# Two semaphore sets in turn, loads awaited by each engine, and the output stored by batch in a twelve-stage transformer kernel

### What does this kernel compute?

```python
x = _layernorm(x + _L0_attn_ref(x, ...))      # stage 0
x = _layernorm(x + _L0_xattn_ref(x, ctx, ...)) # stage 1
x = _layernorm(x + _L0_ffn_ref(x, ...))        # stage 2
...                                            # L1: scan, cross attention, product-key FFN
...                                            # L2: delta-rule heads, convolved attention, experts
x = _layernorm(x + _L3_attn_ref(x, ...))       # stage 9
x = _layernorm(x + _L3_xattn_ref(x, ctx, ctx, mask, ...)) # stage 10
x = _layernorm(x + _L3_ffn_ref(x, ...))        # stage 11
return x
```

### Which lines change?

Semaphores come from two sets of 70 fixed numbers. A part takes the set whose turn it is and, as it begins, GpSimd zeroes the used numbers of the other set with one range instruction; there is no barrier behind it. Parts in a loop zero their own set as a range at the end of the body and keep a barrier. Blocks outside loops end without GpSimd's drain, and some GpSimd streams end with a wait for their own last instruction. The weights of the next stage are issued outside blocks, and each engine waits for this stage's weights itself. ctxT has a semaphore of its own, awaited ahead of stage 1, and is issued last; the order of the other first loads is changed. The last part stores each batch as soon as it is normalised, and leaves out the transposes into XT. In self attention without convolution the scores of the next batch are issued at the end of an iteration, ahead of the transpose of x, and no longer behind it.

```diff
+class SemaphoreSets:
+    def __init__(self, nc):
+        free = [nc.alloc_semaphore(name=f"set{i}") for i in range(2 * SET)]
+        self.numbers = [[h.num for h in free[i * SET:(i + 1) * SET]] for i in range(2)]
...
+    def zero(self, nc, i):
+        if self.used[i]:
+            first = self.numbers[i][0]
+            nc.gpsimd.sem_clear(range(first, first + self.used[i]))
+            self.used[i] = 0
...
-def stage_sems(nc, names):
+def stage_sems(nc, names, looped=False):
+    sets = SETS[-1]
+    mine, other = sets.turn, 1 - sets.turn
+    if not looped:
+        sets.zero(nc, other)
     with ExitStack() as ctx:
-        handles = {n: ctx.enter_context(nc.semaphore(n)) for n in names}
+        handles = {n: ctx.enter_context(nc.semaphore(n, num=sets.numbers[mine][i])) for i, n in enumerate(names)}
         yield namedtuple("Semaphores", handles)(**handles)
-        for h in handles.values():
-            nc.gpsimd.sem_clear(h)
-        nc.all_engine_barrier()
+    sets.used[mine] = len(names)
+    if looped:
+        sets.zero(nc, mine)
+        nc.all_engine_barrier(sem_only=True)
+    else:
+        sets.turn = other
...
# in every part outside loops
-        with stage_sems(nc, sems + NORM_SEMS) as s, nc.Block() as block:
+        with stage_sems(nc, sems + NORM_SEMS) as s, nc.Block(no_gpsimd_drain=True) as block:
...
# self_heads, TensorE's order
                 for j in range(B + 2):
-                    if j < B:
+                    if j == 0 or conv and j < B:
                         scores(j)
...
+                    if not conv and j + 1 < B:
+                        scores(j + 1)
...
# experts_tail, the last part
+                @block.sync
+                def _(sp):
+                    for j in range(B):
+                        sp.wait_ge(s.xnew_ready, j + 1)
+                        sp.dma_start(out[j], wide.xnew[:, j, :]).then_inc(st.x_out, 16)
+                    sp.wait_ge(st.x_out, 16 * B)
...
# program
             def _(sp):
+                sp.dma_start(st.XT[:], dram["x_features"]).then_inc(start_loaded, 16)
+                sp.dma_start(packs[stages[0]], dram[f"pack{stages[0]}"]).then_inc(pack_loaded[stages[0]], 16)
+                sp.dma_start(st.tables[:], dram["tables"]).then_inc(start_loaded, 16)
                 sp.dma_start(st.X[:], dram["x_tokens"]).then_inc(start_loaded, 16)
...
-                sp.dma_start(st.ctxT[:], dram["ctx_features"]).then_inc(start_loaded, 16)
-                sp.wait_ge(start_loaded, 64)
+                sp.dma_start(st.ctxT[:], dram["ctx_features"]).then_inc(ctx_loaded, 16)
+                sp.wait_ge(start_loaded, 48)
...
         for n, i in enumerate(stages):
-            with nc.Block() as block:
-                @block.sync
-                def _(sp, n=n, i=i):
-                    if n + 1 < len(stages):
-                        nxt = stages[n + 1]
-                        sp.dma_start(packs[nxt], dram[f"pack{nxt}"]).then_inc(pack_loaded[nxt], 16)
-                    sp.wait_ge(pack_loaded[i], 16)
+            if n + 1 < len(stages):
+                nxt = stages[n + 1]
+                nc.sync.dma_start(packs[nxt], dram[f"pack{nxt}"]).then_inc(pack_loaded[nxt], 16)
+            for eng in (nc.tensor, nc.vector, nc.scalar, nc.gpsimd):
+                eng.wait_ge(pack_loaded[i], 16)
+                if n == min(1, len(stages) - 1):
+                    eng.wait_ge(ctx_loaded, 16)
...
             STAGES[i](nc, st, dram)
-        with nc.Block() as block:
-            @block.sync
-            def _(sp):
-                sp.dma_start(out.rearrange("b t d -> t b d"), st.X[:]).then_inc(x_out, 16)
-                sp.wait_ge(x_out, 16)
```

More of the change, by code:

```diff
@@ L47, in turns_of @@
             yield turn
-@contextmanager
-def stage_sems(nc, names):
+SET, LAST = 70, 11
+class SemaphoreSets:
+    def __init__(self, nc):
+        free = [nc.alloc_semaphore(name=f"set{i}") for i in range(2 * SET)]
+        self.numbers = [[h.num for h in free[i * SET:(i + 1) * SET]] for i in range(2)]
+        for h in free:
+            nc.release_semaphore(h)
+        self.turn = 0
+        self.used = [0, 0]
+    def zero(self, nc, i):
[3 more added lines that the diff above has]
+            self.used[i] = 0
+SETS = []
+@contextmanager
+def stage_sems(nc, names, looped=False):
[3 more added lines that the diff above has]
+        sets.zero(nc, other)
+    assert len(names) <= SET, len(names)
     with ExitStack() as ctx:
-        handles = {n: ctx.enter_context(nc.semaphore(n)) for n in names}
+        handles = {n: ctx.enter_context(nc.semaphore(n, num=sets.numbers[mine][i])) for i, n in enumerate(names)}
         yield namedtuple("Semaphores", handles)(**handles)
-        for h in handles.values():
-            nc.gpsimd.sem_clear(h)
-        nc.all_engine_barrier()
+    sets.used[mine] = len(names)
[4 more added lines that the diff above has]
+        sets.turn = other
 NORM_SEMS = ["y_ready", "resid_ready", "stats_ready", "meanvar_ready", "vareps_ready", "rstd_ready",
@@ L244, in attention @@
         rk_sb = sb("rk_sb", [P, 2, nf, nk]) if rope else None
-        with stage_sems(nc, ["buffers_cleared"]) as s, nc.Block() as block:
+        with stage_sems(nc, ["buffers_cleared"]) as s, nc.Block(no_gpsimd_drain=True) as block:
             @block.gpsimd
@@ L253, in _ @@
                     pool.memset(sm[:], 0.0).then_inc(s.buffers_cleared, 1)
+                pool.wait_ge(s.buffers_cleared, 3 if conv else 2)
         sems = ["xcur_ready", "ctx_ready", "kern_ready", "side_ready", "side_copied0", "side_copied1", "q_rotated", "k_rotated", "rope_step",
@@ L258, in attention @@
                 "pool_tap", "rows_dve", "summed", "x_summed", "bias_added"]
-        with turns_of(nc, B // per_turn) as turn, stage_sems(nc, sems + NORM_SEMS) as s, nc.Block() as block:
+        with turns_of(nc, B // per_turn) as turn, stage_sems(nc, sems + NORM_SEMS, looped=B > per_turn) as s, nc.Block(no_gpsimd_drain=True) as block:
             batch = lambda j: turn * per_turn + j
@@ L377, in _ @@
                                 pool.tensor_tensor(x_b(j), norm.resid[:, j, :], x_b(j), ALU.add).then_inc(s.x_summed, 1)
+                                if j == per_turn - 1:
+                                    pool.wait_ge(s.x_summed, j + 1)
                         if kind == "norm" and not inner:
                             store_pool(pool, norm, s, x_b(j), j)
+                            if j == per_turn - 1:
+                                pool.wait_ge(s.x_stored, per_turn)
                     if n == -1:
@@ L1909, in l0_ffn @@
                              "vareps_done", "rstd_done", "norm_done", "affine_done", "absmax_ready", "gmax_ready",
-                             "g_step", "xq_done", "wq_step"]) as s, nc.Block() as block:
+                             "g_step", "xq_done", "wq_step"]) as s, nc.Block(no_gpsimd_drain=True) as block:
             @block.gpsimd
@@ L1970, in l0_ffn @@
         wide = all_batches(nc, ctx, st, "l0f")
-        with stage_sems(nc, ["xq_turned", "xqT_ready"] + NORM_SEMS) as s, nc.Block() as block:
+        with stage_sems(nc, ["xq_turned", "xqT_ready"] + NORM_SEMS) as s, nc.Block(no_gpsimd_drain=True) as block:
             @block.gpsimd
@@ L2040, in l1_attn @@
                                  "xdbl_done", "dt_ready", "v_done", "abs_done", "exp_done", "log_done", "sp_step",
-                                 "delta_done", "a_done", "a_negative"]) as s, nc.Block() as block:
+                                 "delta_done", "a_done", "a_negative"]) as s, nc.Block(no_gpsimd_drain=True) as block:
                 @block.gpsimd
@@ L2046, in _ @@
                     pool.tensor_scalar(st.w["m_alog"], st.w["m_alog"], -1.0, None, ALU.mult).then_inc(s.a_negative, 1)
+                    pool.wait_ge(s.a_negative, 1)
                 @block.tensor
@@ L2160, in l1_attn @@
             with stage_sems(nc, ["rows_stored", "dx_ready", "da_ready", "da_reset", "dbx_ready", "scan_done",
-                                 "zc_dve", "zc_pool", "sum_done", "skip_done", "tile_done"] + row_sems) as s, nc.Block() as block:
+                                 "zc_dve", "zc_pool", "sum_done", "skip_done", "tile_done"] + row_sems) as s, nc.Block(no_gpsimd_drain=True) as block:
                 rows_loaded = [s.rows_loaded0, s.rows_loaded1, s.rows_loaded2, s.rows_loaded3]
@@ L2264, in l1_attn @@
         wide = all_batches(nc, ctx, st, "l1a")
-        with stage_sems(nc, NORM_SEMS) as s, nc.Block() as block:
+        with stage_sems(nc, NORM_SEMS) as s, nc.Block(no_gpsimd_drain=True) as block:
             @block.gpsimd
@@ L2408, in experts @@
                 "y_done", "y_copied"]
-        with stage_sems(nc, sems) as s, nc.Block() as block:
+        with stage_sems(nc, sems) as s, nc.Block(no_gpsimd_drain=True) as block:
             weights_loaded, gates_loaded = [s.weights_loaded0, s.weights_loaded1], [s.gates_loaded0, s.gates_loaded1]
@@ L2620, in _, with experts_tail @@
```

(78 more changed lines are left out.)

### What does the profiler show before the change?

How to read it: one execution, slowest core, us unless ns; L and a number is a source line. 1 busy time by engine, 2 the same in 40 slices (tenths; PEclk the granted TensorE clock), 3 DMA queues, 4 the chain that set the end, 5 groups by cost and what they waited for, 6 DMA issues and landing times. The chain is left out here.

```text
span 2838.3 us, 44441 instructions
## 1 busy us (share of the span) xinstructions
PE 2356.7 (83%) x15408; PEld 1882.4 (66%) x15408; DVE 1539.9 (54%) x3310; ACT 1141.0 (40%) x3119; POOL 516.4 (18%) x715
## 2 busy tenths in 40 slices
PE   5799574669999965969877787979996999699997
PEld 3566341237777755869766335869995566599997
DVE  2566648984444432755555553545654556455555
ACT  3556344543343422623210323533332366455553
POOL 0110017971000022300133111000003322100000
PEclk8699788899999987979888888979996899699998
DMA  2000012210000024224200003412210000133331
GB/s 101 9 1 2 31 61 73 70 45 30 1 1 1 1 67 124 56 85 152 81 25 16 1 0 95 129 61 95 90 51 25 11 8 4 62 106 105 106 109 53
DMA packets 57458, 152.20 MB, mean 54 GB/s; under 512 B 16913, under 2 KB 31861, under 8 KB 55234
## 3 DMA queue, kind: packets, MB, share of 16 engines
q1 hardware_dynamic: 57286, 149.99, 17.0%
HBM read 138.48 MB, written 11.50 MB: 53 GB/s over the span
## 5 line engine op out<-in xcount | busy, mean ns | idle before, releaser
L2262 PE MATMUL ps<-l1a_zc,tables_sb 128*128 128x400 f32 x256 | 106.9, 549 | 98.4 <-POOL l1a_zc L2191 61.8
L2262 PEld LDWEIGHTS ps<-l1a_zc,tables_sb 128*128 128x128 f32 x256 | 46.4, 199 | 159.0 <-POOL l1a_zc L2191 90.2
L1760 ACT ACTIVATE l1x_probs<-ps,l1x_nmax 100x361 f32<-100x361 f32 x128 | 70.7, 557 | 189.7 <-DVE l1x_nmax L1842 189.7
L2202 POOL TENSOR_TENSOR l1a_dbx<-l1a_dx,l1a_rows 128x400 f32<-128x400 f32 x128 | 130.2, 1053 | 7.1 <-DMA l1a_rows<-l1a_rows_spilled 5.0
L2610 DVE TENSOR_TENSOR l3f_act_out<-l3f_act_out,l3f_gates 128x800 f32<-128x800 f32 x80 | 79.4, 992 | 82.1 <-ACT l3f_act_out L2566 82.1
L2614 DVE TENSOR_TENSOR l3f_hg_low<-l3f_act_out,l3f_hg_high 128x800 fp32r<-128x800 f32 x80 | 79.5, 993 | 62.9 <-ACT l3f_hg_high L2572 62.9
L2454 PE MATMUL ps<-l3f_x_high,l3f_w_high 128*128 128x400 f32 x320 | 111.4, 348 | 0.0
L2453 PE MATMUL ps<-l3f_x_high,l3f_w_low 128*128 128x400 f32 x320 | 110.9, 347 | 0.5 <-DVE l3f_w_low L2544 0.5
L2566 ACT ACTIVATE l3f_act_out<-ps,l3f_biases 128x800 f32<-128x800 f32 x80 | 74.3, 929 | 92.0 <-PE ps L2455 92.0
L2455 PE MATMUL ps<-l3f_x_low,l3f_w_high 128*128 128x400 f32 x320 | 110.8, 346 | 0.0
L2454 PE MATMUL ps<-l3f_hg_high,l3f_w_high 128*128 128x400 f32 x320 | 110.2, 344 | 0.0
(11 more groups left out here) (666 smaller groups left out, 6686.7 us busy)
## 6 DMA issues: line engine op xcount, KB each, us to landing
l3f_landing<-l_ffn_units SPq DMA_DIRECT2D x40, 513.0 KB, 3.4
l3f_gates<-l3f_gates SPq DMA_DIRECT2D x40, 400.0 KB, 3.5
l2x_a_taps<-l2x_taps_spread SPq DMA_DIRECT2D x8, 1912.5 KB
l2f_landing<-l_ffn_units SPq DMA_DIRECT2D x17, 771.0 KB, 4.3
l1a_rows<-l1a_rows_spilled SPq DMA_DIRECT2D x32, 400.0 KB, 3.5
l1f_gates<-l1f_gates SPq DMA_DIRECT2D x16, 800.0 KB, 4.0
l1f_positions<-l1f_bd SPq DMA_DIRECT2D x16, 621.9 KB
l1f_landing<-l_ffn_units SPq DMA_DIRECT2D x16, 512.0 KB, 3.5
```

Source lines behind the costliest of these rows:

```text
L2202: pool.tensor_tensor(dbx[:, n % BUFS, :], dx[:, j, m, :], rows[:, g % RING, 0, :], ALU.mult).then_inc(s.dbx_ready, 1)
L2262: pe.matmul(y_bank(m), st.ident, zc[:, n % DONE, :], start=(i == 0), stop=(i == NS - 1)).then_inc(s.sum_done, 1)
```

### How fast was the old version?

| quantity | value |
|---|---|
| median of 3 runs | 2831.58 us (2828.62 to 2831.77) |
| profiled execution, its time | 2840.09 us |
| profiled execution, its span | 2838.3 us |
| mean granted TensorE clock | 0.899 |
| TensorE busy | 2356.7 us (83%) |
| VectorE busy | 1539.9 us (54%) |
| ScalarE busy | 1141.0 us (40%) |
| GpSimd busy | 516.4 us (18%) |
| DMA, mean over the span | 54 GB/s |

### What did the forecast say?

All engines wait at stage boundaries while GpSimd zeroes semaphores one by one, nearly all of it on the path. Savings of 50 + 3 + 9 + 5 = 67 us from 2831.6 give 2765 us, range 2740 to 2786 us.

### Did it help?

The edit saved 2.5% of the run time.

| quantity | before | after |
|---|---|---|
| median time | 2831.68 us (2828.62 to 2838.56, 4 runs) | 2758.61 us (2755.74 to 2764.93, 4 runs) |
| profiled execution, its time | 2840.09 us | 2755.74 us |
| span | 2838.3 us | 2753.6 us |
| mean granted TensorE clock | 0.899 | 0.915 |
| TensorE busy | 2356.7 us | 2334.3 us |

The changed kernel takes 0.9751 of the time before (95% interval 0.9734 to 0.9768), 73 us less. VectorE's busy time is the same to 0.2 us. TensorE's is 22 us less: 4.0 us are the 16 transposes that the last part no longer makes, and 17.2 us lie in the first part, where the same 784 matmuls ran at a higher granted clock (0.89 in place of 0.72). One of the ten further executions of the unchanged kernel took 7756.81 us where the others took 2817.04 to 2832.36; the ratios leave it out, and nothing recorded tells its cause.

The account below looks back on a forecast made before the run.

Parts of the forecast that it names:

- moving those clears off the path: At stage boundaries: 29 boundaries' clears move behind the next stage's work, six looped ones clear a range; 50 us saved.
- The blocks between stages: Between stages: dropping the extra block per stage, 2.2 us over 11 waits, gives 3 us together with the shorter drains.
- the shorter drains: At block ends: shorter drains, counted together with the dropped extra block per stage, give 3 us.
- The head: Before the first stage: without awaiting ctxT, 2.96 MB, the first stage should start near 12 us; 9 us saved.
- The tail: After the last normalisation: storing by batch and dropping the transposes leaves 3.5 us instead of 8.7; 5 us saved.
- the order of the scores: First stage, TensorE: moving the scores one place changes only what stands beside a transpose; 0 to 2 us, taken as 0.
- the way to the other side: Boundaries, head, TensorE clock: first instructions not ready, ctxT wins nothing, denser TensorE loses clock; 2840 us, chance of slower 0.02.

### Why was the prediction right, and which of its steps missed?

**The main cause is that GpSimd no longer zeroes the semaphores one by one while all engines wait.** The prediction took 50 us for moving those clears off the path, from a wait of 54.8 us over 35 boundaries. With the single clears, their barrier and GpSimd's drain put back, the changed kernel was about 55 us slower (0.9944 of the time before, where the change alone gives 0.9751), and the gaps between parts grew by 53.4 us. The mechanism and the size held. What the prediction left whole splits in two: with one range clear per part but the barrier kept, the gaps are 11.7 us above the changed kernel's, so 41.7 us is the number of clears (667 single ones, each starting 71 ns after the last, became one range per part), and 11.7 us is what remained to be taken off the path. By the times of the same runs it is about 36 and 19 us, with 10 us either way.

**The blocks between stages were worth more than forecast.** The prediction gave 3 us to them and the shorter drains, from SyncE's 2.2 us over 11 waits. When the clears were put back but not these blocks, the gaps stayed 6.5 us under those of before, 6.1 of them at the eleven boundaries between stages. SyncE waited 0.2 us in each of these blocks, while the boundary became about 0.6 us shorter without one: its wait was too small a measure, and what makes up the rest was not taken apart. The drains came back with the clears and so lie in the 53.4 us; no run prices them alone.

**The head gave less than forecast: 6.3 us, not 9.** The start was forecast near 12 us if ctxT no longer had to be awaited, and came at 14.8. In the packet records of the changed kernel, X's last packet ended at 13.0 us, the wait for the first loads ended at 13.9, and the first matmul started at 14.8. The loads that are awaited make 2.9 MB (0.82 for X, 0.82 for XT, 1.05 for the weights, 0.18 for the tables). ctxT, though issued last, started its packets at 7.4 us, while X was still moving, and had moved about 0.8 MB when the wait ended. So the loads ahead of it were done 1 us later than the forecast start, and 1.8 us went by from the last packet to the first matmul. Whether X would have been done sooner without ctxT beside it, no run tells. Awaiting ctxT again moved the start back to 21.4 us and the time up by about 11 us (about 2 to 20 with both intervals); 6.6 us is the start, and the rest is no more than the clock of the first part varies by. The Trainium skill, "DMA: Bandwidth & Descriptors", section "Queues, rings and completion order", has it that completion is not first in, first out per issuing engine, and that a copy is split over at most 16 rings, one on each DMA engine; the overlap of X and ctxT fits that.

**The tail gave 6.6 us, 5 were forecast.** The last normalisation ends 2.4 us before the end, where 3.5 were allowed and 8.7 stood before. The same page of the Trainium skill, section "Anatomy of one DMA — SWDGE (gpsimd) path", puts the fixed part of a DMA at about 2.0 us; that is for another issuing path, and the trace's 2.4 us with the issue of 0.29 us in it is close. No run put the single store back, so the 6.6 us rest on the traces alone.

**The least certain step is the order of the scores, taken as 0 with 0 to 2 us.** Moved alone in the kernel before, it gave about 5 us (0.9981, interval 0.9965 to 0.9996); put back in the changed kernel it cost about 8 us, with overlapping intervals. Both point to more than 2 us, but neither settles it: the kernel before, measured once more without any change, came at 0.9984 (0.9965 to 1.0003), which is 4.5 us of the same kind. The step was judged by what stands beside a transpose, but TensorE works for most of this part, and its granted clock changes between its two levels, 1.2 and 2.4 GHz, six times or more within it. Old order: 111.7, 104.6 and 102.6 us for the part in three traces (two of the kernel before, one of the changed kernel with the order put back), new order: 99.6, 96.7, 101.7, 99.7 and 102.4 in five. The means are 106.3 and 100.0 us, 6 us apart, while one kernel alone varies by 7.1. The mean granted clock was 0.72, 0.83 and 0.85 in the first three and 0.87, 0.89, 0.83, 0.87 and 0.83 in the others. Where it was 0.83 in both, the old order took 104.6 us and the new one 101.7 and 102.4, so 2 to 3 us separate them there, at the upper end of what the prediction allowed. The rest goes with the clock, and no run shows that the order sets the clock. The Trainium skill, "TensorE: Matmul & The Clock Gate", section "Part 1: The HAM clock gate (the "warmup" mystery)", says that a hardware monitor sets the clock by how busy TensorE has been recently; that the clock of one and the same stream falls out differently from run to run fits a stream that is near such a decision, and is not proved by it.

**What the prediction named as the way to the other side came in small part only.** It was that the first instructions of a part are not ready when the barrier opens, that ctxT holds the first loads back altogether, and that a denser TensorE is granted less clock. At most boundaries the first instructions were ready when the barrier opened: the gap of 2.3 us ahead of the last part became 0.4 us, and the 4.25 us behind the first part 0.65. At three they were not, as a load is awaited there: these gaps were 25.7 us in all and still are 22.9. ctxT did share the DMA engines with the first loads, and the start came 6.3 us earlier all the same. The clock did not fall in the denser program; its mean rose from 0.899 to 0.915. Over the span in 40 equal slices, in tenths, it was, first before and then after:

```profile
PEclk8699788899999987979888888979996899699998
```

```profile
PEclk9899779999999978979888888979997999799999
```

The second slice, 71 to 142 us, which holds the end of the first part, rose from 6 to 8, and no slice fell by more than one tenth. Over the 33 parts between the first and the last, the two traces differ by only +3.1 us in 2.6 ms. In all eight traces these parts take 2579 to 2593 us, though they hold the same work, so nothing can be read from 3.1 us.

**Why the sum of 67 us came near 73 us.** The terms were 50 + 3 + 9 + 5. The runs give about 53.4 + 6.5 + 6.3 + 6.6 = 73 us for them. The clears, the blocks and the tail were taken 8.5 us too low in all and the head 2.7 us too high, so the sum is nearer than its terms. If the order of the scores is worth 2 to 8 us besides, that is so much too much for the medians; the interval of the ratio is 5 us either way, the other parts vary by more, and what is left is not settled. The two traces differ by 84.7 us, not by 73, in good part because the first trace of the kernel before caught a slow first part: the second was 7.1 us shorter there.

### What carries over to other kernels?

Look for the stretches in which no engine is busy and add up how often they come: 35 of them, with 54.8 us of waiting, were 2% of a program in which TensorE was busy for 83%. Clearing as a range brings most of it (about 42 of 53 us here) once a part's semaphores have neighbouring numbers; a second set of semaphores, cleared while the next part already works, brings the rest, together with ends of blocks without GpSimd's drain. Before a difference of 10 us in a TensorE-bound part is put down to an edit, trace the unchanged kernel twice.

### What did the runs show of the hardware?

- A clear of one semaphore lasts 44 ns, but in a row of them one starts every 71 ns (median), and 667 of them in 35 rows took 48.0 us; the clears of the changed kernel, each over a whole part's semaphores, last 44 to 283 ns, 4.7 us in all.
- TensorE's mean granted clock over the same 784 matmuls was 0.72 in one execution and 0.83 in another of the same kernel, 111.7 and 104.6 us for the part.
- The gaps between parts repeat almost exactly: over 34 of them, two traces of the unchanged kernel differ by 0.5 us, where their first parts differ by 7.1.
- A load issued last can move beside those ahead of it: ctxT's packets started at 7.4 us, X's last one ended at 13.0, and some 0.8 MB of ctxT had moved when the wait for the loads ahead ended at 13.9 us.
